# Reordering a burst of cross-attention on TensorE: first maxima behind the first pair's scores, one P V slot behind V

## The edit

On TensorE, the first maxima of a burst move from ahead of the first pair's scores to behind them, and the wait for V's eviction moves with them. In all bursts of a step but the last, the fourth P V slot moves from ahead of the V projection to behind it. The rows of the maximum are no longer taken from pair one's bias in the score banks at a step's start; a product with `of_head` makes them at the end of the step before, and ScalarE copies them from there. VectorE lays the start value for seven pairs (2, 4, ... 14) instead of six, and does so in the last step too. On VectorE the output copy, the normalisation and the splits of the weights move behind V's eviction, and three stages move to another burst.

```diff
-OT_IN, Y_IN, SPLIT_V_IN, SPLIT_K_IN, Q_IN = 1, 2, 3, 2, 5
+OT_IN, Y_IN, SPLIT_V_IN, SPLIT_K_IN, Q_IN = 2, 3, 3, 1, 5
...
-        LAID = tuple(range(4, PAIRS, 2))
+        LAID = tuple(range(2, PAIRS, 2))
         def laid(n, pair):
-            return n < STEPS - 1 and pair in LAID
+            return pair in LAID
...
                 if laid(n, pair):
                     pe.wait_ge(s_laid, n * len(LAID) + LAID.index(pair) + 1)
-                elif pair > 1:
+                else:
                     bias(n, pair)
-                elif pair == 1:
-                    pe.wait_ge(s_rows, n + 1)
...
+            def rows_of_max(n, bank):
+                pe.wait_ge(s_mr, n + 1)
+                for h in range(2):
+                    mm = pe.matmul(ps[:, bank, h * TQ:(h + 1) * TQ], of_head[:, h, :], q_max[:, n % 2, :],
+                                   start=True, stop=True)
+                mm.then_inc(s_bias, 1)
...
             def burst(n, q):
-                at_least(pe, s_vl, n * KCH + q)
                 if q == 0:
                     pe.wait_ge(s_red, (n + 1) * NU)
-                    pe.wait_ge(s_mr, n + 1)
+                    at_least(pe, s_rows, n and n + 1)
+                    begin(n)
+                scores(n, 2 * q)
+                at_least(pe, s_vl, n * KCH + q)
...
-                if q == 0:
-                    begin(n)
-                    bias(n, 1).then_inc(s_bias, 1)
-                    bias(n, 0)
                 maxima(2 * q, n + 1, MX)
-                scores(n, 2 * q)
                 scores(n, 2 * q + 1)
                 pe.wait_ge(s_red, (n + 1) * NU + 2 * q + 1)
                 maxima(2 * q + 1, n + 1, MX)
...
-                    pv_before(n, q)
+                    early = 4 if q == PERIODS - 1 else 3
+                    pv_before(n, q, range(early))
                     pe.wait_ge(s_red, (n + 1) * NU + 2 * q + 2)
...
                     project_v(q, n, MX)
+                    if q == PERIODS - 1:
+                        rows_of_max(n + 1, SIDE)
+                    pv_before(n, q, range(early, 4))
                     if c < STEPS * KCH:
                         pe.wait_ge(s_kl, c - KCH)
                         project_k(c % KCH, c // KCH, PV)
...
# ScalarE
-                    if q == 0:
-                        take_rows(n)
...
+                    if q == PERIODS - 1 and n + 1 < STEPS:
+                        take_rows(n + 1, SIDE)
...
# VectorE, step(n)
                     if laid(n, 2 * q + 2):
                         lay(n, 2 * q + 2)
-                    if q == 0 and n > 0:
-                        take_output(n - 1)
-                        normalise(n - 1)
...
-                    if q == SPLIT_V_IN + 1 and n + 1 < STEPS:
-                        split_v(n + 1)
-                    if q == SPLIT_K_IN + 1 and n + 2 < STEPS:
-                        split_k(n + 2)
...
                     if not last:
                         take_v(q, n, MX)
+                    if q == 0 and n > 0:
+                        take_output(n - 1)
+                    if q == 1 and n > 0:
+                        normalise(n - 1)
+                    if q == SPLIT_V_IN + 1 and n + 1 < STEPS:
+                        split_v(n + 1)
+                    if q == SPLIT_K_IN + 1 and n + 2 < STEPS:
+                        split_k(n + 2)
```

More of the change, by code:

```diff
@@ L61 @@
 AHEAD = 2
-OT_IN, Y_IN, SPLIT_V_IN, SPLIT_K_IN, Q_IN = 1, 2, 3, 2, 5
-FILLED, TAIL_FILLED = 4, 10
+OT_IN, Y_IN, SPLIT_V_IN, SPLIT_K_IN, Q_IN = 2, 3, 3, 1, 5
+FILLED, TAIL_FILLED = 7, 13
 LOW_BY_DVE = (3,)
@@ L125, in perceiver @@
         by_max = sb("by_max", [P, P], FP16)
+        of_head = sb("of_head", [P, 2, P], FP16)
         v_sb = sb("v_sb", [P, NV, CS, 2, OW], FP16)
@@ L499, in pv @@
                     at_least(pe, s_or, n)
+                if g == 0:
+                    pe.wait_ge(s_rows, 1)
                 if s % CS == 0:
@@ L513, in pv, with pv_before @@
                 mm.then_inc(s_pv, 1)
-            def pv_before(n, q):
-                for s in range(4):
+            def pv_before(n, q, slots=range(4)):
+                for s in slots:
                     g = (n * PERIODS + q - 1) * 4 + s
@@ L609, in last_step @@
                     if q == 0:
+                        pe.wait_ge(s_rows, n + 1)
                         begin(n)
-                        bias(n, 1).then_inc(s_bias, 1)
-                        bias(n, 0)
                     scores(n, 2 * q)
@@ L652, in _ @@
             max_rows(0)
+            rows_of_max(0, ACC)
             for n in range(STEPS - 1):
@@ L863, in exponentials, with take_rows @@
                      ACT.Exp, scale=XSCALE).then_inc(s_exp, 2)
-            def take_rows(n):
+            def take_rows(n, bank):
                 act.wait_ge(s_bias, n + 1)
                 at_least(act, s_laid, n * len(LAID))
-                first = SCORE_BANKS[1][0]
-                copy(minus_max[:, :, :], ps[:, first:first + 2, 0:TQ], ACT.Copy).then_inc(s_rows, 1)
+                copy(minus_max[:, :, :].rearrange("p h q -> p (h q)"), ps[:, bank, :], ACT.Copy).then_inc(s_rows, 1)
             def high_parts(n, pair):
@@ L940, in _ @@
             take_max(0)
+            take_rows(0, ACC)
             for n in range(STEPS):
@@ L1304, in fill @@
                     pool.wait_ge(s_fill, count + i + 1)
-            fill(0, (one_row[:, :], 1.0), (ones_b[:, :], 1.0), (v_sb[:, :, :, :, 2 * XD:OW], WS), (by_max[:, :], MS))
+            fill(0, (one_row[:, :], 1.0), (ones_b[:, :], 1.0), (v_sb[:, :, :, :, 2 * XD:OW], WS), (by_max[:, :], MS), (of_head[:, :, :], 0.0),
+                 *((of_head[MINE[h], h, :], MS) for h in range(2)))
             for j in LOW_BY_POOL:
```

## The program it belongs to

```python
# batch 2, 256 latent rows of 256, context of 4096 rows, 16 heads of 64
q = (layernorm(x) @ w_q).reshape(B, Q, HEADS, HEAD_DIM).transpose(0, 2, 1, 3)
k = (ctx @ w_k).reshape(B, Kl, HEADS, HEAD_DIM).transpose(0, 2, 1, 3)
v = (ctx @ w_v).reshape(B, Kl, HEADS, HEAD_DIM).transpose(0, 2, 1, 3)
scores = jnp.einsum('bhqd,bhkd->bhqk', q, k) * scale
attn = jax.nn.softmax(scores, axis=-1)
x = x + einsum('bhqk,bhkd->bhqd', attn, v) @ w_o
...
# then a hyperbolic self-attention and a top-1 mixture of experts on x
```

## Where the time went without the edit

| what | value |
|---|---|
| median of 3 runs | 527.79 us (525.88 to 543.71) |
| profiled execution | 528.45 us, span of its slowest core 526.7 us |
| spans of the eight cores | 519.8 to 526.7 us |
| TensorE (PE) busy | 494.8 us, 94% |
| ScalarE (ACT) busy | 375.0 us, 71% |
| VectorE (DVE) busy | 369.7 us, 70% |
| GpSimd (POOL) busy | 305.8 us, 58% |
| idle of PE before the maxima (L455) | 7.9 us in all, most of what is named ended by V's eviction on VectorE |
| copy that lays a start value (L1105) | 1.22 us, 42 times |

### Its profile

The page is one execution under the profiler, slowest core; times in us unless marked ns, Lnnn a source line. Parts: engine busy times, 40 slices in busy tenths (PEclk is TensorE's granted clock), DMA queues, the critical chain, the costliest instruction groups (busy, mean ns, idle before and its releaser), DMA issues.

```text
span 526.7 us, 17483 instructions; the slowest of 8 cores (519.8 to 526.7 us)
## 1 busy us (share of the span) xinstructions
PE 494.8 (94%) x7559; PEld 367.0 (70%) x7559; DVE 369.7 (70%) x469; ACT 375.0 (71%) x505; POOL 305.8 (58%) x266
## 2 busy tenths in 40 slices
PE   2989999999999999999999999999999889989986
PEld 1336777777767776777777767777777678868856
DVE  4895777778777877787777777777777754655433
ACT  3757878777877777777777787778777778734930
POOL 0705767667676766666666676667667777830000
PEclk9998999999999999999999999999999999997978
DMA  8783000000100010001000000000000000000000
GB/s 228 250 292 110 2 26 8 2 13 2 31 2 11 4 33 1 12 2 33 1 2 11 13 3 2 12 2 2 2 12 2 2 3 2 3 1 1 2 0 7
DMA packets 6126, 15.20 MB, mean 29 GB/s; under 512 B 914, under 2 KB 3490, under 8 KB 5794
## 3 DMA queue, kind: packets, MB, share of 16 engines
q1 hardware_dynamic: 6050, 14.09, 8.6%
HBM read 14.02 MB, written 0.07 MB: 27 GB/s over the span
## 4 chain that ended last, share of the span: by engine, by line
PE 66%; DVE 23%; ACT 6%; issue 3%; DMA 1%; POOL 0%; SPq 0%; ACTq 0%; DVEq 0%
PE ps L490 16%; PE ps L444 11%; PE ps L455 7%; DVE v_sb L1084 6%; DVE m_part L1065 6%; PE ps L507 5%; PE ps L511 4%; PE ps L509 4%; PE ps L470 4%; ACT v_sb L841 3%; DVE ps L1105 3%; PE ps L526 2%; DVE k_lo L1058 2%; PE ps L433 2%; ACT p_hi L876 2%
## 5 line engine op out<-in xcount | busy, mean ns | idle before, releaser
L1318 POOL TENSOR_TENSOR p_lo<-p_raw,p_hi 128x512 f16<-128x512 f32 x247 | 291.5, 1201 | 145.1 <-ACT p_hi L876 145.1
L1065 DVE TENSOR_REDUCE m_part<-ps 128x2 f32<-128x1024 f32 x128 | 155.6, 1223 | 65.7 <-PE ps L455 65.7
L861 ACT ACTIVATE p_raw<-ps 128x1024 f32<-128x1024 f32 x128 | 131.6, 1028 | 38.0 <-issue 33.0
L876 ACT ACTIVATE p_hi<-ps 128x1024 f16<-128x1024 f32 x128 | 130.5, 1019 | 0.0
L507 PEld LDWEIGHTS ps<-v_sb,p_hi 128*128 128x128 f16 x1024 | 93.0, 98 | 15.4 <-issue 13.2
L507 PE MATMUL ps<-v_sb,p_hi 128*128 128x65 f16 x1024 | 100.8, 193 | 0.6 <-POOL p_lo L1318 0.5
L509 PE MATMUL ps<-v_sb,p_hi 128*128 128x64 f16 x1024 | 100.3, 192 | 0.0
L511 PE MATMUL ps<-v_sb,p_lo 128*128 128x65 f16 x1024 | 100.1, 194 | 0.0
L509 PEld LDWEIGHTS ps<-v_sb,p_hi 128*128 128x128 f16 x1024 | 93.9, 97 | 0.1
L511 PEld LDWEIGHTS ps<-v_sb,p_lo 128*128 128x128 f16 x1024 | 93.9, 97 | 0.0
L444 PE MATMUL ps<-wv_hi,ctx_hi 128*128 128x128 f16 x512 | 89.1, 219 | 0.0
(11 more groups left out here) (172 smaller groups left out, 768.8 us busy)
## 6 DMA issues: line engine op xcount, KB each, us to landing
stage<-in_ctx SPq DMA_DIRECT2D x8, 512.0 KB, 10.6
stage<-in_w SPq DMA_DIRECT2D x2, 2048.0 KB, 12.1
wqk_raw<-in_wqk SPq DMA_DIRECT2D x8, 256.0 KB, 4.4
wv_raw<-in_wv SPq DMA_DIRECT2D x8, 128.0 KB, 3.2
wo_raw<-in_wo SPq DMA_DIRECT2D x8, 128.0 KB, 2.1
aqk_T<-in_aqk SPq DMA_DIRECT2D x1, 512.0 KB, 14.4
avo_T<-in_avo SPq DMA_DIRECT2D x1, 512.0 KB, 15.7
x_sb<-in_x SPq DMA_DIRECT2D x1, 256.0 KB, 3.5
```

The costliest lines, as they stand in the source:

```text
L861: copy(p_raw[:, s:s + 2, :, :].rearrange("p k h q -> p h k q"), ps[:, first:first + 2, :].rearrange("p h (k q) -> p h k q", k=2), ACT.Exp, ...
L876: copy(p_hi[:, s:s + 2, :, :].rearrange("p k h q -> p h k q"), ps[:, first:first + 2, :].rearrange("p h (k q) -> p h k q", k=2), ACT.Exp, ...
L1065: nc.vector.tensor_reduce(m_part[:, j, t, :], ps[:, bank:bank + 2, :], AX.X, ALU.max) \
L1318: nc.gpsimd.tensor_tensor(p_lo[:, s % NP, :, :].rearrange("p h q -> p (h q)"), p_raw[:, s % NX, :, :].rearrange("p h q -> p (h q)"), p_hi[ ...
```

## Expected

Bound: TensorE's in-order stream with the loop through two PSUM banks shared by maxima and V. Burst stalls +39, last bursts -2, boundaries -3, biases -3, row products +2: 528 + 33 = 561, taken as 559 us, range 540 to 569.

## Measured

The kernel now needs 7.6% more time.

| | before | after |
|---|---|---|
| median, us | 527.02 (4 runs) | 566.4 (565.95 to 567.25, 4 runs) |
| ratio | 1 | 1.0757 (1.0726 to 1.0788) |
| span of the slowest core, us | 526.7 | 565.4 |

What follows compares the result with a forecast made beforehand.

Steps and rivals of the forecast that it cites:

- The stall to be removed: TensorE before a burst's first maxima, waiting for V's eviction: 0.28 us a burst, claimed to go with the change.
- The first new stall: TensorE between first and second maxima: 1.10 us of work left in 1.75 us, so it stands 0.65 us a burst.
- The second new stall: TensorE behind three P V slots, before the second reduction frees the banks: about 0.33 us, except in a step's last burst.
- The burst and the seven steps: Net 0.70 us more for each of 56 bursts, 39 us, less 2 us for the seven last bursts.
- The last step: VectorE lays 1.22 us per even pair there, perhaps on the path; no further gain counted.
- The step boundaries: Seven boundaries lose their wait for the rows of the maximum: estimated 3 us saved in all.
- The other side: Reductions early enough to cost nothing, 0.28 us stalls and boundary waits gone: about 508 us; chance of faster 0.08.

## Review

### Why the prediction was right in direction and size, and which term it missed

The kernel became 39.4 us slower. The main cause: TensorE's program order took the first pair's scores (0.66 us) out of the interval between the first and the second maxima. The two maxima share two PSUM banks, so the second cannot start before VectorE has reduced the first, 1.70 us from start to start: 1.23 us of reduction and the way there and back. The work between them fell to 1.09 us, and TensorE stood 0.61 us in the bursts of the seven steps, about 34 us in 56 bursts. With the order put back alone the kernel took 537.01 us instead of 566.4, and the ratio to the kernel before fell from 1.0757 to 1.0197; with the order unchanged but the reductions cut to half their columns (0.69 us each; the other half's maxima left out) it took 523.08 us, ratio 0.9926.

Point by point:

- The stall to be removed. The prediction said that 0.28 us a burst ahead of the first maxima would go. V's eviction did cease to hold TensorE (in one burst it ends at 271.30, the maxima start at 272.20), but only 0.19 us were gained. The prediction took 0.22 us, the distance of one K matmul from the next, as the least from the last K matmul to what follows. It is 0.31 us: in all 54 bursts of the seven steps that project K, scores or bias start that long after the last K matmul, and no run has less. What takes these 0.10 us was not found.
- The first new stall, TensorE behind the first reduction. Forecast 0.65 us, measured 0.61 us. The new order alone, in the kernel before, cost 24.2 us in the seven steps, 0.43 us a burst, over the 0.37 forecast by the terms 0.65 and 0.28; 0.61 - 0.19 = 0.42 accounts for it.
- The second new stall, behind the second reduction. With one P V slot moved behind V, the other three end before that reduction does. Forecast 0.33 us, read as 0.28 us; with the slot put back alone the seven steps took 14.3 us less, 0.29 us for each of 49 bursts.
- The burst and the seven steps. Forecast 0.70 us more a burst; the one shown lasts 7.19 us, 0.74 more than one of 6.45 us before (maxima at 244.79 and 251.24). The stalls give 0.61 + 0.29 - 0.19 = 0.71. That this meets 0.70 so closely is in part luck: both new stalls were forecast a little too long, by 0.04 us each, and the gain was too, by 0.09. The terms forecast for the seven steps make about 34 us; measured +35.4 us.
- The last step is the term that was mis-sized. The prediction saw that VectorE would lay a start value there, "perhaps on the path", and counted nothing for it beside seven biases saved, 1.5 us. The copy was on the path: TensorE waited 7.2 us in seven waits, the longest 1.2 us, a whole copy of 1.22 us, and the step grew from 45.0 to 50.7 us on every core. With TensorE's bias put back in that step alone it took 44.9 us. All seven waits lie in the last step; the earlier steps, which lay the same copies, show none. The trace shows a difference: in the earlier steps VectorE lays the copy ahead of V's eviction, in the last step behind it. In a burst of the last step VectorE stood idle 3.26 us for the V projection, evicted V, and laid the copy from 462.87 to 464.09; TensorE's last P V matmul had started at 462.76, and the scores followed at 464.14. ScalarE had read the copy's banks for the last time by 461.17, so by estimate a copy laid ahead of the eviction would have ended near 462.4, in time. This was not tried; and the last step has no K projection either that could cover a late copy. A bias of 0.22 us was exchanged for a wait of 1 us.
- The step boundaries. By the prediction's estimate 3 us would be saved there in all. The trace agrees: at six boundaries the first bias started 0.78 us after the last K matmul before, and 0.31 us after the change, 2.8 us together.
- The rest of the change. With order, slot and last step all put back, the kernel ran at a ratio of 0.9936 (0.9914 to 0.9958), about 3 us below the kernel before. What remains there is the product for the rows, pair two laid and VectorE's order; which of them brings it was not separated.

The sum was 561 us and the figure given 559, without a reason for the 2 us taken off; 566.4 was measured. Most of the difference is the last step, +5.7 us where -1.5 us stood in the sum. It is partly hidden by start and tail of the slowest core, which were 2.4 us shorter after the change because another core was slowest, with a higher granted clock in its tail (0.91 against 0.86); in the mean of the eight cores the spans grew by 41.6 us. That much of the agreement is luck.

The three parts do not add up: undone one at a time they give the seven steps and the last 32.0 + 14.3 + 5.8 = 52 us back, undone together 37.2 + 5.8 = 43. Once maxima stand ahead and all four slots too, V's eviction stalls TensorE again, as before the change: the maxima start 0.50 us after the last K matmul instead of 0.31, and 0.19 us in some 50 bursts are the missing 9 us.

The other side that the prediction named, about 508 us if the reductions cost nothing, comes near the run with halved reductions, 523.08 us. Most of the distance is known: 0.10 us of the old stall and 0.08 us of the first new one stay in each burst, 10 us, and the last step holds 5.7 us.

Two sentences of the Trainium skill bear on the reading. The Trainium skill, "Perfetto Trace Analysis", section "Identifying the Most-Contended Engine", holds matmul busy time a poor measure of how close a kernel is to its limit, because matmuls are pipelined, and points to the busy share of the weight loads among others. The trace agrees in so far as TensorE's busy time rose from 494.8 to 504.8 us with nearly the same matmuls, although the engine stood more, while that of its weight loads stayed at 367.0 and 366.2 us. As shares of the span both fell by five points, from 94% to 89% and from 70% to 65%.

The Trainium skill, "Perfetto Trace Analysis", section "Optimizing Scalar/DVE Operations", says that where VectorE is not saturated but makes bubbles on another engine, breaking its instructions up may let work be completed sooner. VectorE was 67% busy here and made the bubbles; the run with halved reductions shows what a shorter instruction is worth, though it leaves the other half out, and a reduction in two parts was not tried.

### What to carry to other kernels

Before moving work on the engine whose order binds, ask what it covers where it stands: a loop through shared PSUM banks has several waits, and filler taken from one of them opens that one by up to its whole length (here 0.61 us for 0.66 us of scores), while the wait it goes to gives back at most what stalled there (here 1.03 us of filler went to a stall of 0.28 us, and 0.19 us came back). Write the loop as start-to-start times (write, reduce, write, reduce, project, evict), set against each the work that stands in it, and move only the surplus. A copy that another engine hides in one stage need not be hidden in a stage with another order; look at the last step by itself, and at what the copy stands behind on its own engine. And before a named wait is called a stall, compare the distance from start to start with that of a burst that waits for nothing.

### What the runs showed of the hardware

The reduction of PSUM took 1.23 us for 1024 elements a partition and 0.69 us for 512: by the line through these two points 1.05 ns for an element more and, as an estimate, about 0.15 us that does not depend on the length. From the start of the maxima to the start of the reduction there were 0.42 us, and from its end to the next maxima 0.05 us, in the burst shown after the change.

Between the K projection, whose matmuls use 128 partitions, and the products of 64 partitions that follow it (maxima, scores or bias, two of them side by side), there were never less than 0.31 us from start to start in any run, whether or not a wait was named there; K matmuls follow each other at 0.22 us. The way back is alike: 0.31 to 0.32 us from the second maxima to P V, where a bias mostly follows maxima at 0.21 to 0.22.
